# Logits as extra columns, one LoRA group, split first up tiles, eight zeros products, and a new order around the k/v product

**Profiler page.** How to read it: one execution, slowest core, us unless ns; L and a number is a source line. 1 busy time by engine, 2 the same in 40 slices (tenths; PEclk the granted TensorE clock), 3 DMA queues, 4 the chain that set the end, 5 groups by cost and what they waited for, 6 DMA issues and landing times.

```text
span 95.5 us, 1937 instructions; the slowest of 8 cores (93.1 to 95.5 us)
## 1 busy us (share of the span) xinstructions
PE 85.6 (90%) x507; PEld 69.7 (73%) x507; DVE 51.1 (54%) x133; ACT 29.0 (30%) x70; POOL 22.4 (24%) x41
## 2 busy tenths in 40 slices
PE   3879989989999999999999998999998999999500
PEld 1237949768687878799888866999996987788300
DVE  0000498898789703006825013668034878789971
ACT  3100450115732230351125336042265027820000
POOL 5110000405799900033451100072100020000040
PEclk9999999999999999999999999999999999999985
DMA  0969999997407540004033430000000000000003
GB/s 18 258 123 254 376 371 319 319 281 156 95 15 204 124 111 10 0 3 110 7 103 110 115 111 1 0 0 3 0 7 0 0 0 0 0 0 7 3 0 110
DMA packets 3345, 8.89 MB, mean 93 GB/s; under 512 B 429, under 2 KB 839, under 8 KB 2951
## 3 DMA queue, kind: packets, MB, share of 16 engines
q1 hardware_dynamic: 3191, 8.69, 32.6%
q10 hardware_dynamic: 144, 0.08, 0.3%
HBM read 8.50 MB, written 0.26 MB: 92 GB/s over the span
## 4 chain that ended last, share of the span: by engine, by line
PE 66%; DVE 12%; issue 9%; DMA 6%; ACT 2%; DVEq 1%; POOLq 1%; POOL 1%; SPq 0%; ACTq 0%
PE D L908 14%; PE U L897 11%; DMA x<-d_x 6%; PE M L897 5%; PE M L953 4%; DVE x L773 4%; PE D L1032 3%; PE T L807 3%; PE M L1010 3%; PE M L859 2%; PE M L832 2%; PE T L1032 2%; PE U L1032 2%; PE M L961 2%; PE M L837 2%
## 5 line engine op out<-in xcount | busy, mean ns | idle before, releaser
L409 POOL TENSOR_TENSOR rstd<-mv,mhalf 128x1 f32<-128x1 f32 (+1 forms) x11 | 7.3, 663 | 57.1 <-DVE mv L619 56.9
L908 PE MATMUL D<-dn_w,r 128*128 128x256 f32 x64 | 15.9, 380 | 0.3 <-ACT r L487 0.3
L908 PEld LDWEIGHTS D<-dn_w,r 128*128 128x128 f32 x64 | 11.8, 190 | 2.1 <-issue 0.7
L897 PE MATMUL U<-x1T,up_w 128*128 128x256 f32 x44 | 11.4, 388 | 0.2 <-DVE x1T L560 0.2
L897 PEld LDWEIGHTS U<-x1T,up_w 128*128 128x128 f32 x44 | 8.0, 190 | 2.3 <-issue 1.4
L487 ACT ACTIVATE r<-U,cols 128x256 f32<-128x256 f32 x11 | 5.2, 474 | 10.1 <-PE U L897 10.1
L587 DVE SCALAR_TENSOR_TENSOR stage<-stage 128x512 f32<-128x512 int32 x8 | 7.5, 941 | 0.0
L897 PE MATMUL M<-x1T,up_w 128*128 128x256 f32 x20 | 5.3, 386 | 0.0
L832 PE MATMUL M<-x 128*128 128x256 f32 x8 | 4.1, 667 | 1.1 <-DMA x<-d_x 1.1
L570 DVE COPY g<-M 128x128 f32<-128x128 f32 x1 | 0.3, 292 | 8.2 <-PE M L832 8.2
L683 DVE TENSOR_TENSOR kvn<-M,kvn 128x256 f32<-128x256 f32 x2 | 0.8, 424 | 7.0 <-PE M L975 7.0
(11 more groups left out here) (184 smaller groups left out, 172.7 us busy)
## 6 DMA issues: line engine op xcount, KB each, us to landing
stage<-d_q SPq DMA_DIRECT2D x3, 1024.0 KB, 12.2
mup<-d_moe_up SPq DMA_DIRECT2D x5, 256.0 KB, 2.8
mdn<-d_moe_dn SPq DMA_DIRECT2D x5, 256.0 KB, 2.7
stage<-d_q SPq DMA_DIRECT2D x2, 512.0 KB, 7.1
l<-d_l SPq DMA_DIRECT2D x1, 520.0 KB, 16.3
x<-d_x SPq DMA_DIRECT2D x2, 256.0 KB, 4.5
late<-d_lora SPq DMA_DIRECT2D x4, 64.0 KB, 4.7
rows<-d_rows SPq DMA_DIRECT2D x1, 256.0 KB, 16.5
```

Of the source, the lines that this page charges most:

```text
L409: g.tensor_tensor(rstd[n][:, at], mv[n][:, at, 1], mhalf[:, 0:at.stop - at.start], ALU.pow).then_inc(ln_r[n], 1)
L897: op = mm(u_bank(n), up_w[:, t, k * P:(k + 1) * P], x1T[:, t, half(h)], start=t == 0, stop=t == DT - 1, skip_group_check=True)
L908: return mm(presum(2, 2 * h + c), rbuf[n % RING][:, tok(c)], dn_w[:, k, :], start=k == 0 and (c == 0 or h == 1), stop=k == HT - 1, skip_gr ...
```

**Starting point.**

| | before |
|---|---|
| median of 3 runs | 96.42 us (96.39 to 96.60) |
| the profiled execution's own time | 97.09 us |
| its span on the slowest core (core 6) | 95.5 us |
| spans of the 8 cores | 93.1 to 95.5 us |
| TensorE busy | 85.6 us, 90% |
| VectorE busy | 51.1 us, 54% |
| ScalarE busy | 29.0 us, 30% |
| GpSimd busy | 22.4 us, 24% |
| chain that ended last | TensorE 66%, VectorE 12%, issue 9%, DMA 6% |

**Task.**

```python
x = ln(x + x @ softmax(x.T @ x).T)                       # per batch
x = ln(x + relu(x @ (dequant(up) + lora) + b) @ (dequant(down) + lora) + b)
xs = (roll(x, -256) @ W_shift.T) * g + x * (1 - g)       # second layer
xn = layernorm(xs) * gamma + beta
k, v = xn @ W_key.T, xn @ W_value.T
states = scan(s * exp(decay) + exp(-u * sigmoid(k)) * v)
x = ln(x + states @ W_output.T)
logits = x @ gate_w                                      # 8 experts, top 2
x = ln(x + sum_e gate_e * (gelu(x @ w1_e + b1_e) @ w2_e + b2_e) + shared(x))
```

**Modification.** The logit weights become eight extra columns: beside the shift weights (so the shift product of an own tile's neighbour gives its own x2's part), beside the last two expert up tiles in the composition, and beside the centred output weights. VectorE scales one part (own_logit) and adds the other. The separate logit steps go. LoRA groups 4.5 and 6.7 become one, with banks Tb. up.0 and up.1 are run by token tile; x1T.1 is copied by ScalarE. There are eight zeros products at the start, and fill.2 goes. up.15 stands ahead of down.13. rbc.1 stands directly behind kv.1. hS.4 and hS.6 stand ahead of h.1.3. Expert outputs alternate banks by token tile with a wait for each.

```diff
-    warm.6 energy.0 ...
+    warm.8 energy.0 ...
-    fill.0 x1T.0 fill.1 x1T.1 fill.2 up.0 up.1 up.2 up.3 down.0 down.1 lora.4.5 up.4 up.5 down.2 down.3 x1T.2 lora.6.7 up.6 up.7
+    fill.0 x1T.0 fill.1 x1T.1 up.0.0 up.1.0 up.0.1 up.1.1 up.2 up.3 down.0 down.1 lora.4.5.6.7 up.4 up.5 down.2 down.3 up.6 up.7 x1T.2
...
-    up.14 down.13 up.15 down_last.0 down_last.1
-    h.0.0 y2T.2 y2T.3 h.0.1 shift.3 shift.2 h.0.2 y3T.3 y3T.2 h.0.3 kv.1 x2T.3 h.0.4 rbc.1 h.1.0 logits h.1.1 h.1.2
-    outp.0 outp.1 hS.0.2.1.3.8 logitsS h.1.3 rbc4 h.1.4 hS.6.4.9.5.7 shared.0 gT shared.1 gbias eprod.2 ...
+    up.14 up.15 down.13 down_last.0 down_last.1
+    h.0.0 y2T.2 y2T.3 h.0.1 shift.3 shift.2 h.0.2 y3T.3 y3T.2 h.0.3 kv.1 rbc.1 x2T.3 h.0.4 h.1.0 h.1.1 h.1.2
+    outp.0 outp.1 hS.0.2.1.3.4.6.8 h.1.3 rbc4 h.1.4 hS.9.5.7 shared.0 gT shared.1 gbias eprod.2 ...
...
-        fold_banks = Ub + Db + [Mb[1], Db[1], Mb[1], Db[1]]
+        fold_banks = Ub + Db + [Mb[1], Db[1]] + Tb
...
         def u_bank(n):
-            return ring_banks[n % 3][:, 0:HALF]
+            return (ring_banks[n % 3] if n < HT else Ub[n % 2])[:, 0:HALF]
+        def beside_gates(n, s):
+            if n == 3:
+                return Mb[s == 0][:, 0:DE]
+            return Mb[0][:, 0:DE] if s == 0 else Tb[1][:, 2 * D - DE:2 * D]
+        def exp_out(e, o):
+            n = 2 * e + o
+            return e_banks[n % 4][:, n // 4 % 2 * D:(n // 4 % 2 + 1) * D]
...
+            def own_logit(o):
+                dve.wait_ge(shift_ps[2 * o], 1)
+                dve.wait_ge(ln_r[2], o + 1)
+                v.tensor_scalar(own_logits[:, o, :], beside_gates(3, 2 * o)[:, D:DE], rstd[2][:, 2 * o + 1:2 * o + 2], None, ALU.mult).then_inc(logit_x2, 1)
...
+                    if name == "x1T" and s > 1:
+                        pe.wait_ge(added, s + 5)
...
-            def up(n):
+            def up(n, part=None):
                 h, k = divmod(n, HT)
-                if n >= 3:
+                if n >= HT:
+                    pe.wait_ge(hid_r, n - 1)
+                elif n >= 3:
                     pe.wait_ge(hid_r, n - 2)
...
+                at, out = (half(h), u_bank(n)) if part is None else (tok(part), u_bank(n)[:, tok(part)])
                 for t in range(DT):
-                    op = mm(u_bank(n), up_w[:, t, k * P:(k + 1) * P], x1T[:, t, half(h)], ...
+                    op = mm(out, up_w[:, t, k * P:(k + 1) * P], x1T[:, t, at], start=t == 0 and not part, ...
...
             def kv(h):
+                if h == 0:
+                    pe.wait_ge(logit_x2, 1)
...
             def rbc4():
                 pe.wait_ge(ln_r[4], 1)
+                pe.wait_ge(pick, 2)
...
-            def logits():
-                pe.wait_ge(kv_sb, 2)
-                pe.wait_ge(*copied("x2T", 3))
-                for o in range(2):
-                    for t in range(DT):
-                        mm(Mb[1][:, o * E:(o + 1) * E], x2T[:, t, tok(o)], gw[:, t, :], ...
...
             def eprod(u):
                 e = u - FIRST
-                if e < 4:
-                    pe.wait_ge(h_mul, e + 1)
-                else:
-                    for o in range(2):
-                        pe.wait_ge(exp_acc[o], e - 2)
                 pe.wait_ge(h_gelu, u + 1)
                 for c in range(2):
-                    op = mm(e_banks[e % 4][:, c * D:(c + 1) * D], hb[u // 2][:, u % 2, tok(c)], mdn[:, u, :], ...
-                op.then_inc(exp_ps, 1)
+                    if e < 2:
+                        pe.wait_ge(h_mul, 2 * e + c + 1)
+                    else:
+                        pe.wait_ge(exp_acc[c], e)
+                    mm(exp_out(e, c), hb[u // 2][:, u % 2, tok(c)], mdn[:, u, :], ...).then_inc(exp_ps, 1)
```

More of the change, by code:

```diff
@@ L35 @@
 LGROUPS, LROWS = 4, 32
-W_SH, W_KV, W_WO, W_GW, N_L1 = 0, DT * D, DT * D + DT * P, DT * D + DT * P + D, DT * D + DT * P + D + DT * E
+DE = D + E
+W_SH, W_KV, W_WO, N_L1 = 0, DT * DE, DT * DE + DT * P, DT * DE + DT * P + D
+N_MUP = NU * D + 2 * DT * E
 PLAN = {
     "pe": """
-    warm.6 energy.0 energy.1 energy.2 energy.3 energy_own.0 energy_own.1 energy_own.2 energy_own.3 mirror xT.0 xT.1 lora.0.1.2.3 xT.2 xT.3
+    warm.8 energy.0 energy.1 energy.2 energy.3 energy_own.0 energy_own.1 energy_own.2 energy_own.3 mirror xT.0 xT.1 lora.0.1.2.3 xT.2 xT.3
     PT.0 PT.1 attn.0.0 attn.1.0 attn.0.1 attn.1.1 attn.2.0 attn.2.1 attn.3.0 attn.3.1
-    fill.0 x1T.0 fill.1 x1T.1 fill.2 up.0 up.1 up.2 up.3 down.0 down.1 lora.4.5 up.4 up.5 down.2 down.3 x1T.2 lora.6.7 up.6 up.7
+    fill.0 x1T.0 fill.1 x1T.1 up.0.0 up.1.0 up.0.1 up.1.1 up.2 up.3 down.0 down.1 lora.4.5.6.7 up.4 up.5 down.2 down.3 up.6 up.7 x1T.2
     down.4 down.5 wo_turn x1T.3 down.6 down.7 compose.0
     up.8 compose.1 up.9 centre y2T.0 y2T.1 down.8 up.10 shift.1 shift.0 down.9 up.11 down.10 up.12 y3T.1 y3T.0 down.11 x2T.1 kv.0 up.13 down.12 rbc.0
-    up.14 down.13 up.15 down_last.0 down_last.1
-    h.0.0 y2T.2 y2T.3 h.0.1 shift.3 shift.2 h.0.2 y3T.3 y3T.2 h.0.3 kv.1 x2T.3 h.0.4 rbc.1 h.1.0 logits h.1.1 h.1.2
-    outp.0 outp.1 hS.0.2.1.3.8 logitsS h.1.3 rbc4 h.1.4 hS.6.4.9.5.7 shared.0 gT shared.1 gbias eprod.2 eprod.3 eprod.4 eprod.5 eprod.6 eprod.7 eprod.8 eprod.9
+    up.14 up.15 down.13 down_last.0 down_last.1
+    h.0.0 y2T.2 y2T.3 h.0.1 shift.3 shift.2 h.0.2 y3T.3 y3T.2 h.0.3 kv.1 rbc.1 x2T.3 h.0.4 h.1.0 h.1.1 h.1.2
+    outp.0 outp.1 hS.0.2.1.3.4.6.8 h.1.3 rbc4 h.1.4 hS.9.5.7 shared.0 gT shared.1 gbias eprod.2 eprod.3 eprod.4 eprod.5 eprod.6 eprod.7 eprod.8 eprod.9
     """,
     "act": """
-    softmax.0 xT.0 softmax.1 xT.2 PT.0 PT.1 x1T.0 up.0 up.1 up.2
-    up.3 wo_mean gate_consts up.4 up.5 x1T.2 up.6 up.7 wo_turn x1T.3 compose.0 up.8 compose.1 b2_high up.9 y2T.0 up.10 up.11 keep_scale.0
+    softmax.0 xT.0 softmax.1 xT.2 PT.0 PT.1 x1T.0 x1T.1 up.0 up.1 up.2
+    up.3 wo_mean gate_consts up.4 up.5 up.6 up.7 x1T.2 wo_turn x1T.3 compose.0 up.8 compose.1 b2_high up.9 y2T.0 up.10 up.11 keep_scale.0
     y3T.1 y3T.0 up.12 x2T.1 up.13 kv_copy.0 up.14 kv_tanh.0 kv_exp.0 up.15
@@ L60 @@
     mirror softmax.0 softmax.1 soft_scale.0 xT.1 soft_scale.1 xT.3 deq.0 add.0 deq.1
-    ln_sum.1.0 ln_aggr.1.0 ln_sum.1.1 ln_aggr.1.1 ln_apply.1.0 ln_apply.1.1 add.1 x1T.1 deq.2 add.2
+    ln_sum.1.0 ln_aggr.1.0 ln_sum.1.1 ln_aggr.1.1 ln_apply.1.0 ln_apply.1.1 add.1 deq.2 add.2
     ln_sum.1.2 ln_aggr.1.2 ln_sum.1.3 ln_aggr.1.3 deq.3 ln_apply.1.2 ln_apply.1.3 add.3 deq.4 add.4
     deq.5 add.5 deq.6 add.6 deq.7 add.7 y2.0 y2.1 centre kv_consts y2T.1 ln_sum.2.0 ln_sum.2.1 ln_aggr.2.0 ln_aggr.2.1
-    keep.0 keep.1 keep_scale.1 y3.1 y3.0 ln_sum.3.1 ln_sum.3.0 ln_aggr.3.1 ln_aggr.3.0 kvn.0 wkv.0 scan.0
+    keep.0 keep.1 keep_scale.1 y3.1 y3.0 ln_sum.3.1 ln_sum.3.0 ln_aggr.3.1 ln_aggr.3.0 own_logit.0 kvn.0 wkv.0 scan.0
     y2.2 y2.3 ln_sum.2.2 ln_sum.2.3 ln_aggr.2.2 ln_aggr.2.3 keep.3 keep.2 keep_scale.3 y3.3 y3.2
-    ln_sum.3.3 ln_sum.3.2 ln_aggr.3.3 ln_aggr.3.2 kvn.1 wkv.1 scan.1
+    ln_sum.3.3 ln_sum.3.2 ln_aggr.3.3 ln_aggr.3.2 own_logit.1 kvn.1 wkv.1 scan.1
     residual.0 residual.1 ln_sum.4.0 ln_sum.4.1 ln_aggr.4.0 ln_aggr.4.1 gating gate_scale hmul.0 hmul.1 gates gates_write hmul.2 hmul.3 hmul.4
@@ L115, in build_program @@
     d_l1 = dram("l1", [P, N_L1])
-    d_mup = dram("moe_up", [P, NU * D])
+    d_mup = dram("moe_up", [P, N_MUP])
     d_mdn = dram("moe_dn", [P, NU * D])
@@ L156, in build_program @@
         stage = sb("stage", [P, 8 * 2 * FOLD])
-        mup, mdn = sb("mup", [P, NU, DT, P]), sb("mdn", [P, NU, D])
+        mup, mdn = sb("mup", [P, N_MUP]), sb("mdn", [P, NU, D])
         up_w = sb("up_w", [P, DT, H])
@@ L175, in build_program @@
         l1 = sb("l1", [P, N_L1])
-        shr = l1[:, W_SH:W_KV].rearrange("p (t d) -> p t d", t=DT)
+        shr_gw = l1[:, W_SH:W_KV].rearrange("p (t d) -> p t d", t=DT)
+        shr = shr_gw[:, :, 0:D]
         kvr = l1[:, W_KV:W_WO].rearrange("p (t s) -> p t s", t=DT)
-        gw = l1[:, W_GW:N_L1].rearrange("p (t e) -> p t e", t=DT)
         kvg = sb("kvg", [P, DT, P])
-        wo_all, wo_mean, woc = sb("wo_all", [P, D]), sb("wo_mean", [P, 1]), sb("woc", [P, D])
-        wocT, wc = sb("wocT", [P, DT, S]), sb("wc", [P, 5 * P + E])
+        wo_all, wo_mean, woc = sb("wo_all", [P, D]), sb("wo_mean", [P, 1]), sb("woc", [P, DE])
+        wocT, wc = sb("wocT", [P, DT, S]), sb("wc", [P, 5 * P])
         kvc = sb("kvc", [P, 4])
@@ L196, in build_program @@
         b2_hi, b2_m, b2_parts = sb("b2_hi", [GR, D], F32R), sb("b2_m", [GR, D]), sb("b2_parts", [GR, D], F32R)
-        logit = sb("logit", [P, 2, 2 * E])
+        logit, own_logits = sb("logit", [P, 2, 2 * E]), sb("own_logits", [P, 2, E])
         below, lower, margin = (sb(n, [P, 2, E]) for n in ("below", "lower", "margin"))
@@ L248, in build_program @@
         b2_h, b2_split = sem("b2_h"), sem("b2_split")
-        logit_ps, pick, gate_e, gate_v, gT_ps, gT_done = (
-            sem(n) for n in ("logit_ps", "pick", "gate_e", "gate_v", "gT_ps", "gT_done"))
+        logit_x2, pick, gate_e, gate_v, gT_ps, gT_done = (
```

(100 more changed lines are left out.)

12 lines of the change are left out of this document (5 added, 7 removed).

**Predicted.** TensorE, busy 90% of the span with a nearly unbroken queue, was taken to bound the changed stages. Terms 0.9 + 1.5 + 0.3 + 0.8 + 0.4 = 3.9 us gave 92.5 us, range 91.2 to 94.7.

**After the run.** The kernel now needs 3.8% less time.

| | before | after |
|---|---|---|
| median of 5 runs each | 96.6 us | 93.0 us |
| ratio, 95% interval | 1 | 0.9618 (0.9585 to 0.965) |
| profiled execution: time, slowest core's span | 97.09 us, 95.5 us (core 6) | 94.53 us, 93.0 us (core 3) |
| spans of the 8 cores | 93.1 to 95.5 us | 89.4 to 93.0 us |
| TensorE busy on that core | 85.6 us | 83.2 us |

The kernel is 3.6 us faster. The profiled execution of the changed kernel lies above the median because of core 3 alone, whose first product on x started only at 6.00 us; the other seven cores span 89.4 to 91.1 us.

A forecast was written before the change was run, and what follows sets the result against it.

The forecast's parts named there:

- the second layer: Second layer's terms: last relu tile 0.28 us sooner, scan savings 0.8 us once, other small gains 0.4 us.
- The start: Start of the kernel: two more zeros products let core 6's clock rise earlier; up to 1.9 us, 0.9 taken.
- The first layer: Layer one: up halves start 0.7 us sooner, one LoRA group saves 1.1 us; 1.5 of 1.8 us taken.
- The last relu tile: Second layer: the last relu tile comes 0.28 us sooner.
- The scan: Second layer, up to the scan: logit products gone (0.96 us), earlier rstd rows (about 0.9 us); 0.8 us once.
- The rest: Second layer: composition products, shorter queue behind the states and finer expert waits, 0.4 us in all, an estimate.
- The other side: Reused banks make TensorE wait for VectorE and the clock rises no sooner: 97.0 us; chance of slower 0.04.

**Why the prediction was right, and where its terms were not.**

**The main cause.** The forecast was 92.5 us (91.2 to 94.7), the measurement 93.0 us, from 96.6. The kernel became faster because TensorE bounds it nearly throughout, and two things moved its queue: 2.8 us from the first turn of layer one on, where matched cores took 72.9 us before and 70.1 us after, and a start that lets TensorE's clock rise sooner. With six instead of eight zeros products the changed kernel lost 1.1 us (ratio 0.9732 against 0.9618), and the kernel before gained 1.6 us from eight (ratio 0.9832, 0.9798 to 0.9866). The closeness of the total is in part luck: the second layer gave 0.5 us less than its terms said, the first 0.3 us more.

**The start, forecast 0.9 us: the mechanism held, the size is uncertain.** The step was that two more zeros products close the gap before x arrives, cost nothing since the second half of x comes later still, and bring the slowest core nearer the faster ones. The energy products on the slowest core of before, core 6, fell from 634 to 380 ns. The forecast size fits the changed kernel, which lost 1.1 us (give or take 0.5) without the two products, and is low for the kernel before, where they gave 1.3 to 2.0 us. The forecast read it from one pair of cores in one execution, and from a count of 5 products against 15 in the same 2 us, in which the 15 were mostly of a narrower form. The rise varies between cores and executions, and the slowest of eight pays for the worst one: with eight zeros products 39 of 40 profiled cores had risen by 7.5 us, with six 12 of 24, seven of these in one execution.

**The first layer, forecast 1.5 of 1.8 us: it gave 1.8 us.** With the LoRA products in two groups again the stretch from the first turn to the last expert sum took 71.28 us instead of 70.08, so one group is worth 1.20 us; with the first two up tiles whole it took 70.7 us, so the halves are worth 0.6 us. The term took 0.3 us off because VectorE's folds follow closely, and that discount was too large for most cores and right for two: in the profiled execution only cores 3 and 6 waited for a fold, 0.41 and 0.26 us. A limit that the step did not name showed as well, the load of the second layer's up weights, 0.3 to 0.9 us on three other cores. They were not the slowest, so it cost no time in that execution.

**The last relu tile, forecast 0.28 us: this step failed.** It took the order of TensorE's list for what decides. The last up tile was ready sooner, but ScalarE works its own list, in which the tanh and exp of the first k/v half stand ahead of that relu. It began the relu at 55.03 us, right behind them, and TensorE's wait of 0.28 us stayed.

**The scan, forecast 0.8 us for both savings once: right in kind.** The first product with the states came 0.69 us sooner in the matched pair (leads of 1.81 us before that stage and 2.50 us at it). The step said that the removed logit products and the earlier rstd rows name the same time. The runs show how: TensorE's queue and the chain through rstd rows, k/v product, tanh, exp and scan ended within 0.4 us of each other. The rstd rows moved alone in the kernel before gave 0.55 us; everything else in this layer without them 0.14 us; both 0.98 us. The forecast missed the price of having only one half: with the rstd rows put back the changed kernel lost 2.0 us (ratio 0.9828). In its trace TensorE waited 1.26 us for the scan, which cost 0.8 us, and on four of eight cores its clock then fell to the 1.2 GHz level. Whether that fall is the rest of the 2.0 us stays open: the slowest cores of its two other comparable executions had a mean granted clock of 0.996 and 0.990, too high for such a fall.

**The rest, forecast 0.4 us: about 0.3 us.** The expert stage gave 0.26 us and the moved products with the states 0.02 us. The two small products that left the composition gave 0.14 us there (a lead of 1.79 us ahead of it and 1.93 us behind it), but at the last down products the lead was 1.84 us, no more than the 1.88 us of layer one. Together the second layer gave 0.98 us where the terms said 1.5 us.

**The other side, forecast as 97.0 us.** It had TensorE wait for VectorE at reused banks. The waits are small: 0.41 and 0.26 us for a fold on two cores, none at the k/v products for the new logit step, and at the expert products 0.30 us of VectorE for TensorE. The fold's 0.41 us stood on core 3, the slowest of the profiled execution, and so lengthened that one; it is far from the 97.0 us.

**What to carry to other kernels.**

When one engine's queue and a chain through other engines end together, neither saving alone pays in full (0.14 and 0.55 us alone, 0.98 us together); plan both, and read from the waits which ends last after the first. A product moved forward helps only if the engine behind it has its list in the same order. A kernel of all cores pays for its slowest core, so work that makes a variable start less variable, such as products on zeros while TensorE would wait for input, can be worth more than one pair of cores shows.

**What was not expected of the hardware.**

TensorE's clock fell after a single wait of 1.26 us with products close together ahead of it and behind it, on four of eight cores with the same program and the same wait. With the third rstd rows put back behind other products, the trace shows granted 0.50 from 70.0 to 73.4 us on core 2, products with the states 0.63 instead of 0.38 us, the stretch from the first turn to the last expert sum 72.12 to 72.74 us instead of 70.81 to 71.02. With a wait of 0.4 to 0.6 us at the same place, in the changed kernel and with six zeros products, it fell on none of 16 cores, nor on any core in the traces of the five other kernels. The Trainium skill, on the page "TensorE: Matmul & The Clock Gate", section "HAM oscillation — how this bites in real kernels", describes the clock falling in waits between groups of products and the next group starting slow; it tells of waits of about 3 to 5 us for loads. Here the trace shows the same after a wait for VectorE's scan, and a much shorter one, 1.26 us, was enough; the measurement decides. Why it is four cores and not all is left open.
